# A mixer's u and v as three fp32r products of split operands, in place of one float32 product

## The edit

The weights wuv and the transposed xn are each split into a high half (fp32r) and a low half. u and v are then made by `split_matmul` in three passes each. ScalarE copies the weights' high half once; VectorE makes the weights' low half once and xn's low half in each batch. `t_bank` is freed by VectorE's low half and no longer by ScalarE's copy, and TensorE's wait for it stands before all three passes. The unsplit weights are loaded into the half of `acc` that batch 1 writes first.

```diff
@@ -103,7 +103,9 @@
                 return sb(name, shape, dt, first)
 
 
-            wuv_sb = sa("wuv_sb", [P, 2 * D1])
+            wuv_sb = acc[:, 1, 0, :]
+            wuv_hi = sa("wuv_hi", [P, 2 * D1], F32R)
+            wuv_lo = sa("wuv_lo", [P, 2 * D1], F32R)
             projT_sb = sa("projT_sb", [P, 2 * M])
             wk_sb = sa("wk_sb", [P, H // 2, P])
             wv_sb = sa("wv_sb", [P, H // 2, P])
@@ -123,7 +125,8 @@
             bias_u = sa("bias_u", [P, 2])
             coef_sb = sa("coef_sb", [P, 2, NB])
             xn = sa("xn", [P, TPB, P])
-            xnT = sa("xnT", [P, POS])
+            xnT_hi = sa("xnT_hi", [P, POS], F32R)
+            xnT_lo = sa("xnT_lo", [P, POS], F32R)
             v_hist = sa("v_hist", [P, NB, 2, POS])
             u_sb = sa("u_sb", [P, 2, POS])
             ln1 = sa("ln1", [P, 9, TILES])
@@ -202,6 +205,8 @@
         wk_full, wk_hi_done, wk_lo_done = sem("wk_full"), sem("wk_hi_done"), sem("wk_lo_done")
         wvo_full, wvo_hi_done, wvo_lo_done = sem("wvo_full"), sem("wvo_hi_done"), sem("wvo_lo_done")
         wq_full, wq_hi_done, wq_lo_done = sem("wq_full"), sem("wq_hi_done"), sem("wq_lo_done")
+        wuv_hi_done, wuv_lo_done = sem("wuv_hi_done"), sem("wuv_lo_done")
+        xnT_hi_done = sem("xnT_hi_done")
         xn_done, shortcut_done, biased = sem("xn_done"), sem("shortcut_done"), sem("biased")
         uv_full, uv_evac = sem("uv_full"), sem("uv_evac")
         kp_full, kp_done, vw_full, vw_done = sem("kp_full"), sem("kp_done"), sem("vw_full"), sem("vw_done")
@@ -336,7 +341,7 @@
             for i in range(2):
                 part = slice(G * i, G * (i + 1))
                 sp.dma_start(wv_sb[:, part, :], wv[:, part, :]).then_inc(ld_wvo[i], 16)
-            sp.dma_start(wuv_sb[:, :], wuv).then_inc(ld_wuv, 16)
+            sp.dma_start(wuv_sb, wuv).then_inc(ld_wuv, 16)
             sp.dma_start(X[:, TPB:2 * TPB, :], x_view[1, :, :, :]).then_inc(ld_x[1], 16)
             for dst, src in ((bias_v[:, :], bv), (bias_u[:, :], bu)):
                 sp.dma_start(dst, src).then_inc(ld_bias, 16)
@@ -587,6 +592,8 @@
             for g in range(NG):
                 act.wait_ge(wvo_full, g + 1)
                 copy(wvo_hi[:, POS * g:POS * (g + 1)], fold_bank[g]).then_inc(wvo_hi_done, 1)
+            act.wait_ge(ld_wuv, 16)
+            copy(wuv_hi[:, :], wuv_sb).then_inc(wuv_hi_done, 1)
             act.wait_ge(consts, CONSTS)
 
             def y2T_high(n):
@@ -614,7 +621,7 @@
                 act.wait_ge(t_full, t_job("xn", n) + 1)
                 if n:
                     act.wait_ge(uv_full, 4 * n)
-                copy(xnT[:, :], t_bank).then_inc(t_free, 1)
+                copy(xnT_hi[:, :], t_bank).then_inc(xnT_hi_done, 1)
                 values(1)
                 if n == 0:
                     act.wait_ge(ld_bias, 16 * 2)
@@ -790,6 +797,8 @@
             keys(0, 0)
             wvo_low(2)
             wvo_low(3)
+            dve.wait_ge(wuv_hi_done, 1)
+            lo(wuv_lo[:, :], wuv_sb, wuv_hi[:, :]).then_inc(wuv_lo_done, 1)
             for n in range(NB):
                 def convolve(m):
 
@@ -801,6 +810,8 @@
                             conv(v.scalar_tensor_tensor(acc[:, n % 2, j, :], v_hist[:, n - m, j, :], coef_sb[:, j, m:m + 1],
                                                         acc[:, n % 2, j, :], ALU.mult, ALU.add))
 
+                dve.wait_ge(xnT_hi_done, n + 1)
+                lo(xnT_lo[:, :], t_bank, xnT_hi[:, :]).then_inc(t_free, 1)
                 if n == 0:
                     first_moments(1)
                 keys(n, 1)
@@ -1127,7 +1138,7 @@
                 transposes(t_bank, [xn[:, t, :] for t in range(TPB)]).then_inc(t_full, 1)
                 context(1)
                 if n == 0:
-                    pe.wait_ge(ld_wuv, 16)
+                    pe.wait_ge(wuv_lo_done, 1)
                 pe.wait_ge(t_free, t_job("xn", n) + 1)
                 for i in range(4):
                     if 4 * n + i >= 2:
@@ -1135,7 +1146,7 @@
                     if n and i == 0:
                         pe.wait_ge(wq_lo_done, n)
                     w = slice(P * ((i + 2) % 4), P * ((i + 2) % 4 + 1))
-                    nc.tensor.matmul(uv_bank[i % 2], wuv_sb[:, w], xnT[:, :], start=True, stop=True).then_inc(uv_full, 1)
+                    split_matmul(uv_bank[i % 2], wuv_hi[:, w], wuv_lo[:, w], xnT_hi[:, :], xnT_lo[:, :]).then_inc(uv_full, 1)
                     if n and i == 0:
                         mixer_out(n - 1)
                 if n == 0:
```

## What the kernel has to compute

```python
xn = _simple_rmsnorm(x)                 # x: 256 x 4 x 128 of a layer-normed input, 4 batches of 512 rows in the kernel
u = silu(einsum('nbe,de->nbd', xn, Wu) + bu)      # d = 256
v = silu(einsum('nbe,de->nbd', xn, Wv) + bv)
...
oh = _toeplitz_causal_fft(vh, zero, pos)          # here: sums over earlier batches with one coefficient each
o = u * o
out = einsum('nbd,ed->nbe', o, Wo) + bo + shortcut
```

## The kernel as it stood

| | before |
|---|---|
| median of 3 runs | 287.53 us |
| the profiled execution's own time | 287.79 us |
| its span in the profile | 286.0 us |
| TensorE matmuls busy, share of the span | 252.6 us, 88% |
| TensorE weight loads busy | 216.8 us, 76% |
| VectorE busy | 190.3 us, 67% |
| ScalarE busy | 162.8 us, 57% |
| GpSimd busy | 124.2 us, 43% |
| the 32 matmul records of u and v (L1138) | 590 / 592 / 697 ns min, median, max, from 17.6 to 72.1 us |

### Its profile

The page is one execution under the profiler, slowest core; times in us unless marked ns, Lnnn a source line. Parts: engine busy times, 40 slices in busy tenths (PEclk is TensorE's granted clock), DMA queues, the critical chain, the costliest instruction groups (busy, mean ns, idle before and its releaser), DMA issues.

```text
span 286.0 us, 5730 instructions
## 1 busy us (share of the span) xinstructions
PE 252.6 (88%) x1700; PEld 216.8 (76%) x1700; DVE 190.3 (67%) x713; ACT 162.8 (57%) x343; POOL 124.2 (43%) x183
## 2 busy tenths in 40 slices
PE   7899998989989999999999999985888979999700
PEld 3658676676779999889988989874877979999700
DVE  5677748569669888998898889898483212222216
ACT  1666465464658777767776777650354636665500
POOL 7438999741101000106510750072257777766610
PEclk9999999999999999999999999997799979999955
DMA  6999999970004000001100110016878669983148
GB/s 186 324 213 178 193 187 179 183 105 2 0 1 149 0 0 3 1 0 40 37 3 0 40 38 3 0 47 189 208 223 229 199 177 284 295 260 106 42 166 274
DMA packets 38446, 34.05 MB, mean 119 GB/s; under 512 B 3581, under 2 KB 31234, under 8 KB 38288
## 3 DMA queue, kind: packets, MB, share of 16 engines
q1 hardware_dynamic: 34384, 28.50, 43.9%
q0 software_dynamic: 2272, 4.24, 4.2%
q10 hardware_dynamic: 1760, 0.94, 1.1%
HBM read 19.80 MB, written 14.32 MB: 119 GB/s over the span
## 4 chain that ended last, share of the span: by engine, by line
PE 57%; DVE 22%; DMA 7%; issue 6%; POOL 4%; SPq 3%; ACT 1%; DVEq 0%; POOLq 0%
PE num L1177 11%; DVE X L918 9%; PE bank L1252 9%; PE bank L1138 5%; PE num L1262 4%; PE num L1116 4%; PE bank L245 3%; PE bank L246 3%; PE bank L247 3%; PE bank L1080 3%; PE num L245 2%; PE num L247 2%; PE num L246 2%; POOL dispatched L541 2%; POOL expert_out L561 2%
## 5 line engine op out<-in xcount | busy, mean ns | idle before, releaser
L918 DVE SCALAR_TENSOR_TENSOR X<-num,rden,X 128x128 f32<-128x128 f32 x256 | 72.1, 344 | 6.6
L1177 PEld LDWEIGHTS num<-kvw_sb,q 128*128 128x128 f32 x512 | 67.9, 194 | 7.9 <-ACT q L580 2.6
L1177 PE MATMUL num<-kvw_sb,q 128*128 128x130 f32 x512 | 69.5, 280 | 1.7 <-DVE X L918 1.7
L541 POOL DMA_INDIRECT dispatched<-rows,slot_i x32 | 31.3, 977 | 52.6 <-DVE rows L984 44.1
L561 POOL DMA_INDIRECT expert_out<-yo,xb x39 | 38.1, 976 | 21.1 <-issue 12.4
L663 ACT ACTIVATE relu_z<-bank 128x512 f32<-128x512 f32 x64 | 38.0, 593 | 15.5 <-PE bank L247 15.4
L1018 DVE TENSOR_TENSOR hid<-bank,silu_g 128x256 f32<-128x256 f32 x39 | 16.4, 423 | 42.1 <-ACT silu_g L688 41.0
L580 ACT ACTIVATE q<-relu_z 128x512 f32<-128x512 f32 x64 | 40.4, 632 | 6.7 <-DVE acc L837 0.8
L1252 PE MATMUL bank<-xT,wgu_sb 128*128 128x128 f32 x312 | 43.6, 285 | 0.2 <-ACT xT L580 0.2
L1252 PEld LDWEIGHTS bank<-xT,wgu_sb 128*128 128x128 f32 x312 | 39.9, 200 | 0.5 <-issue 0.5
L245 PE MATMUL bank<-y2T_hi,feat_hi 128*128 128x512 f32 x64 | 30.4, 474 | 0.1
(11 more groups left out here) (170 smaller groups left out, 396.1 us busy)
## 6 DMA issues: line engine op xcount, KB each, us to landing
wgu_sb<-in_wgu SPq DMA_DIRECT2D x39, 256.0 KB, 3.5
dispatched<-pad_row SPq DMA_DIRECT2D x3, 2795.0 KB, 35.6
xb<-dispatched SPq DMA_DIRECT2D x39, 65.0 KB, 3.1
y_back<-expert_out SPq DMA_DIRECT2D x4, 512.0 KB, 4.7
wd_sb<-in_wd SPq DMA_DIRECT2D x1, 1024.0 KB, 4.9
out<-X SPq DMA_DIRECT2D x4, 256.0 KB, 2.4
X<-in_x SPq DMA_DIRECT2D x3, 256.0 KB, 6.4
expert_out<-yo,xb POOLq DMA_INDIRECT x39, 3.6
```

The lines of the kernel that those rows point to most:

```text
L541: g.indirect_dma_start(out=xs, out_offset=bass.IndirectOffsetOnAxis(ap=slot_i[:, t, k:k + 1], axis=0), in_=rows[:, k, t, :], in_offset=Non ...
L918: v.scalar_tensor_tensor(tile_of(n, t), banks[:, t // 2, t % 2, 0:P], rden[:, h % 2, t:t + 1], tile_of(n, t), ALU.mult, ALU.add).then_inc( ...
L1177: nc.tensor.matmul(num[:, 2 * (h % 2) + t // 2, HA * (t % 2):HA * (t % 2 + 1)], q[:, h % 4, part], kvw_h, start=True, stop=True).then_inc( ...
```

## Expected

The prediction took TensorE to set the pace where the change acts. Three batches at -0.3 us each and 0.3 to 0.4 us lost in the first gave about -0.5 us: 287.0 us, range 285.9 to 288.3 us.

## Timing with the edit

The kernel now needs 0.61% more time.

The changed kernel takes 289.84 us, the median of 33 runs (286.48 to 291.72), against 287.5 us for the kernel before, also 33 runs. The ratio of the times is 1.0061, with a 95% interval of 1.0042 to 1.008: slower by about 1.8 us. The forecast was 287.0 us, with a range up to 288.3 us. The profiled execution took 290.95 us, above the median, with a span of 289.1 us (before: 286.0 us). A second profile of the same kernel, taken beside the experiments, has a span of 287.9 us. The two differ by 1.2 us: the first starts its mixer 0.7 us later and has 0.6 us more between two transfers far behind it, and its slow load there is 0.2 us shorter.

A forecast was written before the change was run, and what follows sets the result against it.

The forecast's parts named there:

- a mere shift: Rest of the kernel, behind the mixer: should only shift in time, with nothing put down for it.
- The products: u and v on TensorE: four split products take about 3.0 us in place of 3.6 us, saving 0.6 us a batch.
- the stop of 0.25 us before the fourth product: TensorE in each batch: the fourth product waits about 0.25 us until ScalarE has emptied the second's bank.
- The waits: Start of u and v: waiting for VectorE's low halves costs 0.3 us in three batches, about 0.9 us in the first.
- The sum in the mixer: All four batches: -0.9 us from three batches, 0.3 to 0.4 us lost in the first, about -0.5 us.
- The way to a slower time: VectorE: low halves delay keys, residual and norms, cancelling the saving, 288.8 us; slower by over 0.3% had chance 0.12.
- Its way to a faster time: Mixer: waits stay hidden, whole saving of some 3 us shows, 284.5 us; faster by over 0.3% had chance 0.32.

The follow-up runs named there:

- batches 1 to 3 alone: The changed kernel, but the first batch keeps the float32 products and doesn't wait for low halves; 289.46 us, ratio 1.0025 to the kernel before.
- the first alone: The changed kernel, but only the first batch is split and the other three keep the float32 products; 288.72 us, ratio 1.0035 to the kernel before.

## Looking back

### Why the prediction was wrong

The forecast was 287.0 us, and the kernel took 289.84 us, a ratio of 1.0061 [1.0042, 1.008] to the kernel before. Two steps failed, one in size and one altogether.

**The main cause: the program, not the products.** The forecast took the rest of the kernel, behind the mixer, as a mere shift and put nothing down for it. That step failed. Three passes in place of one float32 product, which the records show as two matmuls and two weight loads, are 32 TensorE instructions more in all. TensorE's program is fetched in packets of 16 KB while it runs, each taking 0.9 to 2.1 us in the traces. With the longer program one of them starts at 230.6 us (232.0 us in the other trace of the same kernel) and not at 236.5 us. There it meets the first load of the late expert blocks, for which TensorE waits with nothing else to do. That load took 3.17 us (2.94 us) in place of 1.94 us, so 1.2 us of a 1.9 us longer span came from it.

In ten traces of nine kernels, a fetch fell on a late block's load in all five traces of the four kernels with 25 or 32 TensorE instructions more than before, and in none of the five with at most 8 more. The first late block's load took 2.9 and 3.2 us in the two traces with a fetch well inside it, both of the changed kernel, and 1.7 to 2.0 us in the eight others. The last scatter of the routed rows took 5.4 to 5.6 us in the three traces with a fetch inside it, and 3.4 to 4.2 us in the seven others. Take from each timed ratio what the kernel's mixer gained or lost in its trace: the rest is 1.1 to 2.9 us for the five timings with such a fetch in the trace, and -0.7 to +0.6 us for the four without.

Three runs make this more than a coincidence of times:

- The kernel before with 32 TensorE instructions added that only test a semaphore was slower by 1.0% [0.65, 1.35]. It has every product, wait and tile of before. So a longer program is enough. Its trace has a fetch on the scatter, which took 2.1 us more; a second one fell on a load that TensorE was not waiting for.
- With three passes but no low halves and no wait for VectorE, the mixer was 1.9 us shorter and the whole kernel no faster (1.0005 [0.998, 1.003]). A fetch fell on the scatter, 2.0 us longer, and on a load, for which TensorE stood 0.5 us more.
- With two passes and no waits, the program is as long as before and the mixer 4.6 us shorter; the kernel took 4.0 us less (282.75 us beside 286.85 us), and neither transfer was hit. A saving in the mixer is kept when no fetch is in the way.

The Trainium skill, Runtime: NRT & Kernel Launch, Instruction fetch mechanics, says that an engine's program is refilled in blocks of 16 KiB, 256 instructions, and that the cost of a block is mostly hidden. The trace agrees on the size: 15 packets of 16,384 bytes on the instruction queue q8 for TensorE's 3,808 instructions. As to the hiding, the traces show a cost elsewhere: another transfer pays, 1.2 us at the load.

**The clock behind the longer wait.** At the load TensorE stood 2.7 and 2.8 us in the changed kernel's two traces. Behind that wait its granted clock was 0.50, the lower of its two levels, for 3.4 us. The profiled execution of the kernel before stood 1.9 us and has such a stretch too. The seven other traces stood 1.4 to 1.8 us and have none. From the wait's end to the span's end it is 54.7 to 54.8 us with the stretch and 53.3 to 54.1 us without. Few executions of the kernel before have it: a mean granted clock of 0.961 or less stands beside 2 of 60 of them, but beside 24 of 41 of the changed kernel. Of the 35 of these that were timed for the result, the 17 with a higher mean clock have a median of 288.8 us, 1.3 us over the kernel before, about what the mixer and the load account for; the 18 others have 290.1 us. So the clock adds about 1.3 us in half of the executions. That the longer wait brings the lower clock is argued from these counts; no run changed the wait alone.

**The products: the mechanism was right, one term too small.** The forecast gave 3.0 us for the four products of a batch, a saving of 0.6 us. By the distance of starts they took 3.25 us in place of 3.62 us, a saving of 0.4 us. The turns of 0.23 us a pass and the stop of 0.25 us before the fourth product were right. What was missing: the pass behind a first pass that follows a stop starts 0.34 us after it and not 0.23 us, and a batch has two such stops.

**The waits: right at the start of u and v.** The forecast had TensorE start 0.3 us late in batches 1 to 3. In the third batch u and v start 0.52 us behind the last pass ahead of them, where it was 0.23 us: 0.29 us late. In the first batch it had 0.9 us. From the first context product on, u and v start 3.39 us later before and 4.32 us later in the changed kernel's second trace, 0.9 us. With float32 products, but with the splits made and waited for, the mixer was 2.1 us longer, where the forecast's 3 x 0.3 + 0.9 us made 1.8 us.

**The sum in the mixer.** Forecast -0.5 us. Measured +0.2 us: batches 1 to 3 alone gave -0.3 us where -0.9 us was forecast, and the first alone +0.5 us where 0.35 us was forecast. The terms bear this out: a later batch saves 0.4 us and loses 0.3 us, and the first saves 0.4 us and loses 0.9 us. This is the smaller part of the miss.

**The way to a slower time that the forecast named** was that VectorE's low halves push back keys, residual and norms, for 288.8 us. The sign came out so, but not by that way. In batches 1 to 3 the mixer did not become longer, and from the start of u and v in the second batch to their start in the third it took 17.6 us where it took 17.7 us. Its way to a faster time, 284.5 us with the waits hidden, put the saving at some 3 us, though four batches at its own 0.6 us make 2.4 us.

**What stays open.** The changed kernel has two traces, neither of which has a fetch on the last scatter; kernels with a program as long have, so some of its other runs may pay the 2 us there, but no trace shows it. The length of the program does not fix the place of a fetch alone: the kernel with three passes and no low halves has as many TensorE instructions as the changed one, and its fetch came at 197.1 us where the changed kernel's came at 206.7 us. From the mixer to the last scatter it is 113.1 to 113.3 us in seven traces and 113.9 us in three, for no reason that was found. Why one packet of a transfer waits for the fetch was not measured. The Trainium skill, DMA: Bandwidth & Descriptors, Queues, rings and completion order, says that a DMA engine takes turns between its queues by whole packets. What the trace shows fits this: in all three traces with a fetch on the scatter, its last packet started 1.4 to 1.6 us behind the others, within 0.02 us of the end of the fetch, and took 0.45 to 0.48 us in place of 0.16 us. The rows do not say which of the 16 DMA engines a packet ran on.

### What to carry to other kernels

A change that adds instructions to an engine moves its fetches everywhere behind it. Before calling the rest a mere shift, look for transfers that an engine waits for with nothing else to do, and in the result compare their durations and the instruction queue in just those stretches. Check that it is the same transfer in both traces, and that the engine did stand for it. Compare the mean granted clock of many executions too, since the one that was profiled may be a rare one. If a change gains where it acts and nothing at the end, add the same number of idle instructions to the old kernel and time that: it prices the program's length by itself. And count each stop of TensorE at its own price, here 0.1 us beyond the time that it stood.

### What the runs showed of the hardware that I had not expected

- 32 idle TensorE instructions, 51 ns each and mostly hidden in the mixer (0.3 us), made the kernel 1.0% slower, some 2.9 us (medians 286.95 and 290.0 us).
- One 16 KB instruction packet made a transfer of 65 KB land 1.2 us later, and a scatter 2 us later. The scatter's last packet started at the end of the fetch.
- The first float32 matmul records, of 256 columns, took 634 ns in one execution and 379 ns in another of the same program. The rows of that stretch print a granted clock of 1.00 in both, but the trace's record of the clock has no entry before 10.4 us in the slow execution and before 4.9 us in the other, and the records change from 634 to 379 ns at just these times. In the kernel with 32 idle instructions the record does have 0.50, from 8.0 to 11.4 us, and the same records take 634 ns there. So the slow start is the lower clock.
